# A graph network on one core: scan factors, weights and the conv's scanned terms moved from SBUF to PSUM

## What was changed

PSUM becomes one tensor of eight banks, and the old tiles are views of it. The scan factors (`FP`), the weights (`wP`) and the conv's scanned terms (`SP_`) lie in that tensor, over the projection's tiles, which are not in use in these passes. The square of `z` is computed by ScalarE instead of VectorE. The first column of the factors and the last column of the conv's scanned terms are cleared once the projections ahead of a pass are staged.

```diff
-        pT = ps("pT", [P, 2, 512])
-        pP = ps("pP", [P, 3, 512])
+        BANK = 512
+        banks = ps("banks", [P, 8 * BANK])
+        pT = banks[:, 0:2 * BANK].rearrange("p (b n) -> p b n", n=BANK)
+        pP = banks[:, 2 * BANK:5 * BANK].rearrange("p (b n) -> p b n", n=BANK)
...
+        pR = banks[:, 5 * BANK:6 * BANK]
+        pB = banks[:, 6 * BANK:7 * BANK]
+        pS = banks[:, 7 * BANK + 256:8 * BANK]
+        FP = banks[:, 0:SW * J1]
...
+        SP_ = banks[:, 4 * BANK:4 * BANK + C * J1]
+        SP3 = SP_.rearrange("p (c j) -> p c j", j=J1)
+        wP = banks[:, 4 * BANK:4 * BANK + H * J].rearrange("p (h j) -> p h j", j=J)
...
# ScalarE, conv
-                nc.scalar.copy(F3[:, 0:C, 1:J1], keep[:, None, bass.ds(c * J, J)].to_broadcast([P, C, J]))
+                nc.scalar.copy(FP3[:, 0:C, 1:J1], keep[:, None, bass.ds(c * J, J)].to_broadcast([P, C, J]))
                 nc.scalar.copy(X3[:, 0:C, 1:J1], ein_jc.rearrange("p j c -> p c j")).then_inc(X_ready, 1)
                 act.drain().then_inc(ein_free, 1)
+                act.wait_ge(z_ready, c + 1)
+                act.sem_inc(act_turn, 1)
+                nc.scalar.activation(z2[:, :], z[:, :], ACT.Square).then_inc(squares_ready, 1)
...
# ScalarE, GAT
                         for h in range(H):
-                            nc.scalar.activation(F4[:, h, :, 1:J1],
+                            nc.scalar.activation(FP4[:, h, :, 1:J1],
                                                  exps[:, 0, h, None, :].to_broadcast([P, CH + 1, J]), ACT.Exp)
+                        nc.scalar.activation(wP, exps[:, 1, :, :], ACT.Exp)
                         nc.scalar.activation(X4[:, :, CH, 1:J1], exps[:, 1, :, :], ACT.Exp).then_inc(weights_ready, 1)
...
# VectorE, ahead of the conv
+            dve.wait_ge(staged, GROUPS + 1)
+            v.memset(FP3[:, :, 0:1], 0.0)
+            v.memset(SP3[:, :, J:J1], 0.0)
...
# VectorE, conv
-                    v.tensor_copy(X3[:, 0:C, 0:1], S3[:, 0:C, J:J1])
+                    v.tensor_copy(X3[:, 0:C, 0:1], SP3[:, :, J:J1])
                     dve.drain()
-                    v.tensor_tensor_scan(S[:, 0:C * J1], F[:, 0:C * J1], X[:, 0:C * J1], 0.0, ALU.mult, ALU.add)\
+                    v.tensor_tensor_scan(SP_, FP[:, 0:C * J1], X[:, 0:C * J1], 0.0, ALU.mult, ALU.add)\
                         .then_inc(X_free, 1)
...
-                    v.tensor_tensor(z3, S3[:, 0:C, 1:J1], slot_rows[:, b, :, 0:C].rearrange("p j c -> p c j"),
+                    v.tensor_tensor(z3, slot_rows[:, b, :, 0:C].rearrange("p j c -> p c j"), SP3[:, :, 1:J1],
                                     ALU.add).then_inc(z_ready, 1)
...
-                    v.tensor_tensor(z2[:, :], z[:, :], z[:, :], ALU.mult)
                     v.tensor_reduce(part[:, 0, :], z3, AX, ALU.add)
                     dve.drain()
+                    dve.wait_ge(squares_ready, c + 1)
                     v.tensor_reduce(part[:, 1, :], z23, AX, ALU.add)
...
# VectorE, ahead of each GAT pass
+                dve.wait_ge(staged, (L + 2) * GROUPS + 1)
+                dve.sem_inc(dve_turn, 1)
+                v.memset(FP3[:, :, 0:1], 0.0)
...
# VectorE, GAT
                         v.tensor_tensor(X4[:, :, 0:CH, 1:J1],
                                         slot_rows[:, b, :, 0:C].rearrange("p j (h c) -> p h c j", h=H),
-                                        X4[:, :, CH:CH + 1, 1:J1].to_broadcast([P, H, CH, J]), ALU.mult)
+                                        wP[:, :, None, :].to_broadcast([P, H, CH, J]), ALU.mult)
                         dve.drain()
-                        v.tensor_tensor_scan(S[:, :], F[:, :], X[:, :], 0.0, ALU.mult, ALU.add).then_inc(gat_sum, 1)
+                        v.tensor_tensor_scan(S[:, :], FP, X[:, :], 0.0, ALU.mult, ALU.add).then_inc(gat_sum, 1)
```

More of the change, by code:

```diff
@@ L194, in build @@
         ast = [astage[:, k, :].rearrange("p (n r) -> p n r", r=C) for k in range(2)]
-        pT = ps("pT", [P, 2, 512])
-        pP = ps("pP", [P, 3, 512])
+        BANK = 512
+        banks = ps("banks", [P, 8 * BANK])
+        pT = banks[:, 0:2 * BANK].rearrange("p (b n) -> p b n", n=BANK)
+        pP = banks[:, 2 * BANK:5 * BANK].rearrange("p (b n) -> p b n", n=BANK)
         conv_p6 = pP[:, 0:2, 0:3 * (ROW + C)].rearrange("p m (n r) -> p m n r", n=3)
-        pR = ps("pR", [P, 512])
-        pB = ps("pB", [P, 512])
-        pS = ps("pS", [P, 512])
+        pR = banks[:, 5 * BANK:6 * BANK]
+        pB = banks[:, 6 * BANK:7 * BANK]
+        pS = banks[:, 7 * BANK + 256:8 * BANK]
+        FP = banks[:, 0:SW * J1]
+        FP4 = FP.rearrange("p (h c j) -> p h c j", h=H, j=J1)
+        FP3 = FP.rearrange("p (c j) -> p c j", j=J1)
+        SP_ = banks[:, 4 * BANK:4 * BANK + C * J1]
+        SP3 = SP_.rearrange("p (c j) -> p c j", j=J1)
+        wP = banks[:, 4 * BANK:4 * BANK + H * J].rearrange("p (h j) -> p h j", j=J)
         in_dst, in_prev, in_src, in_x, in_w0, in_w = (
@@ L238, in build @@
             sem(n) for n in ("ein_free", "X_ready", "X_free", "z_ready", "z_free"))
+        squares_ready = sem("squares_ready")
         stat_ready, stat_summed = sem("stat_ready"), sem("stat_summed")
```

## The program it belongs to

```python
def reference(x, src, dst, ...):
    # edge convolution with batch norm over the edges
    m = concat([x[dst], x[src] - x[dst]]) @ W.T + b
    m = (m - mean(m, 0)) * rsqrt(var(m, 0) + eps) * gamma + beta
    m = where(m >= 0, m, 0.3 * m)
    x = layernorm(x + segment_sum(m, dst) / max(cnt, 1))
    # three GAT layers, H = 2 heads, C = 32 channels each
    h = x
    for l in (1, 2, 3):
        xs, xd = h @ Ws[l], h @ Wd[l]
        e = leaky_relu((xs * as_).sum(-1)[src] + (xd * ad).sum(-1)[dst], 0.2)
        ex = exp(e - segment_max(e, dst)[dst])
        alpha = ex / segment_sum(ex, dst)[dst]
        h = segment_sum(xs[src] * alpha, dst) + b[l]
        if l < 3: h = relu(h)
    return layernorm(x + h)
```

## Baseline

| what | value |
|---|---|
| time, median of 3 (lowest, highest) | 20467.98 (20462.57, 20486.40) |
| span of the profiled execution | 20470.0 |
| POOL (GpSimd) busy | 15494.0, 76% |
| DVE (VectorE) busy | 6294.0, 31% |
| ACT (ScalarE) busy | 3286.0, 16% |
| gathers of table rows, L431: number, busy, mean | 12500, 14161.9, 1133 ns |
| idle time of GpSimd ahead of them | 3829.4, of it 3809.1 issue |
| GAT multiply L1099: number, mean | 375, 3007 ns |
| GAT scan L1103: number, mean | 375, 3733 ns |
| conv scan L898: number, mean | 125, 3625 ns |
| conv sum L904: number, mean | 125, 3004 ns |

### Its profile

The page is one execution under the profiler, slowest core; times in us unless marked ns, Lnnn a source line. Parts: engine busy times, 40 slices in busy tenths (PEclk is TensorE's granted clock), DMA queues, the critical chain, the costliest instruction groups (busy, mean ns, idle before and its releaser), DMA issues. The chain is left out here.

```text
span 20470.0 us, 46230 instructions
## 1 busy us (share of the span) xinstructions
PE 286.6 (1%) x1224; PEld 237.1 (1%) x1224; DVE 6294.0 (31%) x7022; ACT 3286.0 (16%) x2742; POOL 15494.0 (76%) x13531
## 2 busy tenths in 40 slices
PE   1000000000000000000001000000001000000000
PEld 1000000000000000000001000000001000000000
DVE  1433333335982222222221222222221222222223
ACT  0111111112541111111111111111111111111111
POOL 6777777776347777777777777777777777777777
DMA  7222222223541222222221222222221222222222
GB/s 268 80 69 69 69 69 69 69 69 110 196 155 40 49 50 49 49 49 51 49 49 37 49 49 51 49 49 49 51 49 36 50 49 49 51 49 49 50 50 46
DMA packets 598128, 1347.98 MB, mean 66 GB/s; under 512 B 238800, under 2 KB 259217, under 8 KB 597473
## 3 DMA queue, kind: packets, MB, share of 16 engines
q0 software_dynamic: 428640, 459.97, 13.7%
q1 hardware_dynamic: 169472, 887.87, 11.8%
HBM read 679.96 MB, written 666.95 MB: 66 GB/s over the span
## 5 line engine op out<-in xcount | busy, mean ns | idle before, releaser
L431 POOL DMA_INDIRECT rows<-table,ring_ids x12500 | 14161.9, 1133 | 3829.4 <-issue 3809.1
L1078 DVE TENSOR_TENSOR logit<-rows,alpha_e 128x50 f32<-128x50 f32 x375 | 93.3, 249 | 8435.0 <-DMA rows<-table,ring_ids 8435.0
L654 ACT ACTIVATE F<-exps 128x825 f32<-128x825 f32 x750 | 630.0, 887 | 8875.2 <-DVE exps L1096 8875.2
L1103 DVE TENSOR_TENSOR_SCAN S<-F,X 128x1716 f32<-128x1716 f32 x375 | 1399.8, 3733 | 34.4 <-issue 9.8
L1099 DVE TENSOR_TENSOR X<-rows,X 128x1600 f32<-128x1600 f32 x375 | 1127.5, 3007 | 705.5 <-ACT X L656 705.5
L661 ACT COPY stage_rows<-S 128x1650 f32<-128x1650 f32 x375 | 1233.2, 3289 | 0.0
L904 DVE TENSOR_TENSOR z<-S,rows 128x1600 f32<-128x1600 f32 x125 | 375.5, 3004 | 1884.4 <-DMA rows<-table,ring_ids 1882.6
L620 ACT COPY F<-keep 128x1600 f32 x125 | 191.5, 1532 | 3870.5 <-DMA ein<-conv_dst 3870.5
L660 ACT COPY stage_rows<-run_max 128x50 f32<-128x50 f32 x375 | 88.7, 237 | 2647.0 <-DVE S L1103 2647.0
L431 POOL DMA_INDIRECT node_rows<-sums,end_ring x392 | 389.0, 992 | 127.1 <-issue 119.6
L522 POOL TENSOR_TENSOR z<-ein,bn_t 128x1600 f32<-128x1600 f32 x63 | 216.7, 3440 | 336.3 <-DMA ein<-msgs 314.3
(11 more groups left out here) (213 smaller groups left out, 3289.7 us busy)
## 6 DMA issues: line engine op xcount, KB each, us to landing
sums<-stage_rows SPq DMA_DIRECT2D x438, 850.0 KB, 3.6
rows<-table,ring_ids POOLq DMA_INDIRECT x12500, 2.5
conv_dst<-z SPq DMA_DIRECT2D x25, 4000.0 KB, 26.8
ein<-conv_dst SPq DMA_DIRECT2D x125, 800.0 KB
msgs<-z SPq DMA_DIRECT2D x125, 800.0 KB, 3.5
sums<-rows SPq DMA_DIRECT2D x62, 850.0 KB, 3.8
ein<-msgs SPq DMA_DIRECT2D x63, 800.0 KB, 5.4
rows<-msgs SPq DMA_DIRECT2D x62, 800.0 KB, 5.1
```

The lines of the kernel that those rows point to most:

```text
L431: return pool.indirect_dma_start(out=out_, out_offset=None, in_=table_, in_offset=at(col))
L654: nc.scalar.activation(F4[:, h, :, 1:J1], exps[:, 0, h, None, :].to_broadcast([P, CH + 1, J]), ACT.Exp)
L1103: v.tensor_tensor_scan(S[:, :], F[:, :], X[:, :], 0.0, ALU.mult, ALU.add).then_inc(gat_sum, 1)
```

## Forecast, written ahead of the run

GpSimd's back-to-back gathers were taken to bound the kernel. Removing their stretching, 12500 x (1133 - 944) ns = 2362 us, from 20468 us gave 18106 us, forecast as 18110 us, range 18040 to 18400.

## On the chip

New time over old: 0.8843, so faster.

The changed kernel takes 18099.78 us (median; 18098.85 to 18101.22), the kernel before 20465.28 us in the same series. The ratio is 0.8843 with a 95% interval of 0.8831 to 0.8856, so 2365.5 us are gone.

What follows compares the result with a forecast made beforehand.

Steps and rivals of the forecast that it cites:

- What bounds the kernel: GpSimd's 12500 back-to-back gathers, spans and gaps about 18.0 of 20.47 ms; VectorE, busy 31%, waits for gathers, off the path.
- The main cause: In GAT and conv chunks, gathers stretch beside large VectorE instructions reading two SBUF operands; median gather 944 ns, mean 1133 ns.
- The sum: All gathers: 12500 x (1133 - 944) ns = 2362 us saved, taken over the 2391 us from single instructions.
- The sizes by instruction: GAT 375 x (2.06 + 2.54) = 1725 us, conv 125 x (2.72 + 1.78 + 0.83) = 666 us, together 2391 us.
- half-way case: Scans, second operand still in SBUF, keep stretching gathers: 375 x 2.54 + 125 x 2.72 = 1293 us stay, about 19400 us.
- The case on the slow side: A PSUM operand doesn't free GpSimd; five stretched spans each grow by 10%, about 20.75 ms; slower given 0.02.
- What was said to stay small: ScalarE's extra square (1.5 to 2.9 us), VectorE's wait for it, 11 to 20 us chained work per 31.2 us chunk, DMA 22%.
- The fear that a PSUM operand might lengthen VectorE's instructions: Scans and multiplies get longer with a PSUM operand, part of the about 20.75 ms case; slower given 0.02.

## Afterwards

### Why the prediction was right

The forecast was 18110 us, in a range of 18040 to 18400; the time is 18099.78 us. The mechanism was right as well as the total; the prices of single instructions were not.

**What bounds the kernel.** It said that GpSimd issues 12500 gathers back to back and that VectorE's own time is off the path. So it is: VectorE's instructions kept their lengths (scan 3733 and then 3731 ns, multiply 3007 and then 2987), and the kernel became 2365.5 us faster nevertheless.

**The main cause.** VectorE's large instructions with two SBUF inputs held up the gathers beside them. With one input in PSUM, or with the square of `z` on ScalarE, they don't: the gathers' busy time fell by 2361.2 us, from a mean of 1133 to one of 944 ns, with no gather over 1146 ns left. With the multiply alone put back to two SBUF inputs the kernel took 18912.84 us, and a gather beside it took 3.15 instead of 0.94 us; with the square alone back on VectorE it took 18267.74 us; with the GAT scan reading both inputs from SBUF but writing to PSUM it took 19335.84 us, so it is the inputs that count there and not the number of operands in SBUF. The conv's scan and sum were not put back alone; that they work the same way rests on the gathers beside them, which took 3.66 and 2.72 us before and 0.94 us after. Two SBUF inputs are enough to hold a gather up, but they are not needed: with four f32 copies from SBUF to SBUF added behind each GAT scan, one input each, the kernel took 18900.87 us. The forecast did not depend on that, as VectorE makes no such large copy in these passes.

The Trainium skill, "SBUF — State Buffer", section "Who interferes with whom", states that VectorE and GpSimd share one pair of SBUF ports, and that a VectorE instruction with at most one SBUF input, outside the modes in which it uses two ports for one tensor, does not contend with GpSimd. With the multiply back on two SBUF inputs, one started at 12006.68, inside a gather that ran from 12006.08 to 12007.02; it took 3.02 us (its mean is 3007 ns) and the gather 0.94, so neither waited for the other. On both points the measurement decides.

**The sum.** Taken from the gathers' mean, 12500 x (1133 - 944) ns = 2362 us, it met the traced 2361.2. It held because it assumed nothing on single instructions: all of the excess of the mean over the undisturbed gather would go, and it did. What it left out, about 4 us of the medians' difference, is under 0.1% of the time.

**The sizes by instruction.** The forecast also added up 2391 us from single instructions: 2.06 us for each GAT multiply, 2.54 for each GAT scan, 2.72 for each conv scan, 1.78 for each conv sum and 0.83 for each square. The total is near the measured one, but the terms aren't the price of each instruction. Alone, the multiply costs 2.17, the scan 3.32 and the square 1.35 us. Beside an instruction with two SBUF inputs, a held-up gather ended 0.75 to 0.82 us after it, so what is lost is the time from the gather's start to the instruction's end, less 0.12 to 0.19 us (0.94 less 0.75 to 0.82). A second such instruction right behind a first finds its early part already used up. The forecast's half-way case, in which only the scans went on stretching gathers (given as 19400 us), was too cheap for this reason: the GAT scans alone bring the time to 19335.84 us, before the conv scans are counted. The case on the slow side, in which nothing is freed and the five stretched spans grow by 10%, was given as 20.75 ms; a tenth of them (375 x 6.48 us and 125 x 8.15 us) is 345 us, which makes it 20.81 ms. The forecast didn't rest on either.

**What was said to stay small.** The square takes 1.54 us on ScalarE after 17.86 us of idleness and is done before VectorE needs it. The chunk is set by 25 gathers of 0.94 us and 0.30 us of issue, as forecast. The fear that a PSUM operand might lengthen VectorE's instructions was not borne out: the conv scan took 3625 and then 3632 ns.

**What stays open.** Where in its course a gather is held can be read from the traces, but not what it does there. Beside an instruction with two SBUF inputs it is held at an early place alone: a gather that had been under way for 0.60 us when such a multiply started passed untouched, and in the kernel before a gather that a multiply had held ended 0.77 us after that multiply (10030.25), though the next two-input instruction, the scan, had started at 10029.55. Beside an f32 copy from SBUF to SBUF it is also held near its end: one gather, under way for 0.06 us when the copy started, took 1.21 us and ended 0.12 us after the copy. That the early place is its read of the row ids from SBUF, and the late one a write, is a guess; no run separated them.

### What to carry to other kernels

Where GpSimd issues indirect DMAs back to back, compare the mean gather with the median one: the excess times the count (here 189 ns x 12500) is what the neighbours cost, and the timeline shows which VectorE instructions they are. Put one input of each large two-input instruction in PSUM, or give the instruction to ScalarE where it has the time; moving only the output of the GAT scan left it holding gathers up (19335.84 against 18099.78 us). Don't take "one SBUF input" as the rule: the large f32 copy from SBUF to SBUF held gathers up as well, by 0.53 us for each copy. And don't price such an instruction from one row: the GAT scan cost 2.54 us a time behind a multiply that also held gathers up, and 3.32 us without it.

### What the runs showed of the hardware that was not expected

- A fast f32 copy between two SBUF tiles (1048 ns for 128x1716) stretches gathers although it has one input. The Trainium skill, "VectorE: DVE Perf Modes", section "Mode 2×_2P — use both read ports for one tensor", says that a copy may use both read ports for the two halves of one tensor. The trace agrees as far as it goes: 1.64 elements per ns (1716 / 1048) against the reduction's 0.88 (1600 / 1812).
- ScalarE's copy of the scanned sums to the stage, which reads with a step of 26 elements, took 3289 ns from SBUF and 1531 ns from PSUM. First the row of the changed kernel, then that of the kernel whose GAT scan wrote to PSUM:

```profile
L674 ACT COPY stage_rows<-S 128x1650 f32<-128x1650 f32 x375 | 1233.4, 3289 | 0.0
...
L675 ACT COPY stage_rows<-banks 128x1650 f32<-128x1650 f32 x375 | 573.9, 1531 | 0.0
```

- In the pass between the conv and the GAT layers, where GpSimd adds the shift, the change left the scans with both inputs in SBUF. The instructions of that line in the changed kernel, min/median/max in ns:

```profile
L987 DVE TENSOR_TENSOR_SCAN S<-F,X x63: 3732/6137/6141, 4284.9 to 5355.9; 128x1716 f32<-128x1716 f32 x63
```

Here VectorE is the one that is stretched, from 3732 to 6137 ns. The timeline of the changed kernel shows a scan that starts inside a GpSimd addition and one that doesn't:

```profile
4818.71 3.47 POOL L531 TENSOR_TENSOR z<-rows,bn_t 128x1600 f32<-128x1600 f32 x1 [5.31 <-DMA rows<-msgs]
4819.64 6.14 DVE L987 TENSOR_TENSOR_SCAN S<-F,X 128x1716 f32<-128x1716 f32 x1 [0.20 <-issue]
...
4826.83 2.91 POOL L531 TENSOR_TENSOR z<-ein,bn_t 128x1600 f32<-128x1600 f32 x1 [4.65 <-DMA ein<-msgs]
...
4830.80 3.73 DVE L987 TENSOR_TENSOR_SCAN rows<-rows 128x1716 f32<-128x1716 f32 x1 [0.20 <-ACT F L642]
```

The first scan starts at 4819.64, and the addition ends at 4822.18, 2.54 us later; the scan takes 2.41 us more than the other. So an addition that is under way delays the scan for nearly as long as the addition still runs, which a gather under way did not do to the multiply. The kernel before shows the same median (6137 ns).
